# A two-layer attention block on eight cores: the order of the first stage's products, and two low parts computed by GpSimd

**Profiler page.** One profiled execution on the slowest core, in us unless ns is written; L12 is line 12 of the kernel. 1 busy time (PEld: TensorE's weight loads), 2 busy tenths in 40 slices (PEclk: granted clock), 3 DMA queues, 4 the chain that ended last, 5 costly groups with the idle time before them and its releaser, 6 DMA issues.

```text
span 353.4 us, 5403 instructions; the slowest of 8 cores (352.3 to 353.4 us)
## 1 busy us (share of the span) xinstructions
PE 343.1 (97%) x1852; PEld 234.2 (66%) x1852; DVE 264.4 (75%) x417; ACT 176.4 (50%) x422; POOL 171.2 (48%) x297
## 2 busy tenths in 40 slices
PE   8798999999999999999999999999999999999996
PEld 7665666575455556555344467788888778878775
DVE  3787666777788878677887499869994375489886
ACT  1676655544777768767766834603281332224300
POOL 0233344666777667677444424958650500148450
PEclk9999999999999999999999999999999999999999
DMA  7947000000007000000610033000012000000033
GB/s 183 326 147 239 2 1 1 2 0 0 2 0 241 0 0 3 1 2 0 237 61 1 4 106 132 0 2 0 0 29 92 3 2 0 0 2 0 0 119 121
DMA packets 5786, 18.19 MB, mean 51 GB/s; under 512 B 1024, under 2 KB 1536, under 8 KB 4864
## 3 DMA queue, kind: packets, MB, share of 16 engines
q1 hardware_dynamic: 5760, 17.86, 14.8%
HBM read 15.76 MB, written 2.10 MB: 51 GB/s over the span
## 4 chain that ended last, share of the span: by engine, by line
PE 72%; DVE 9%; issue 6%; POOL 6%; ACT 5%; DMA 2%; SPq 0%; POOLq 0%; DVEq 0%; ACTq 0%
PE fill L432 16%; PE scores L506 12%; PE scores L432 11%; PE pv_ps L432 11%; PE fill L519 8%; PE pv_ps L519 6%; POOL total L1640 4%; DVE neg_max L1079 2%; ACT probs L916 2%; DMA x_in<-in_x 2%; PE pv_ps L486 2%; PE fill L486 2%; DVE centred_t L1261 2%; PE pv_ps L689 1%; ACT centred_t L959 1%
## 5 line engine op out<-in xcount | busy, mean ns | idle before, releaser
L916 ACT ACTIVATE probs<-scores,neg_max 128x512 f32<-128x512 f32 x128 | 86.4, 688 | 52.2 <-DVE neg_max L1079 46.3
L1079 DVE TENSOR_REDUCE neg_max<-scores 128x2 f32<-128x1024 f32 x56 | 67.0, 1216 | 22.0 <-PE scores L506 22.0
L506 PE MATMUL scores<-qq,kk 64*128 64x512 f32 x384 | 53.6, 408 | 2.1 <-ACT probs L916 1.5
L506 PEld LDWEIGHTS scores<-qq,kk 64*128 64x128 f32 x384 | 33.6, 184 | 26.8 <-issue 13.4
L519 PE MATMUL pv_ps<-probs,vs 128*64 128x512 f32 x128 | 30.1, 601 | 0.2
L519 PE MATMUL fill<-probs,vs 128*64 128x512 f32 x128 | 29.8, 600 | 0.1
L1545 POOL TENSOR_TENSOR max_shift<-joint_max,neg_max 128x4 f32<-128x4 f32 x32 | 11.6, 362 | 37.8 <-DVE joint_max L1086 37.7
L1640 POOL TENSOR_TENSOR total<-tok 128x512 f32<-128x512 f32 x4 | 6.9, 1714 | 40.9 <-DVE tok L1437 28.2
L432 PE MATMUL pv_ps<-xn,wqk 128*128 128x512 f32 x96 | 26.0, 398 | 0.2 <-ACT xn L880 0.2
L916 ACT ACTIVATION_READ_ACCUMULATOR probs<-scores,neg_max 128x1 f32 x128 | 26.1, 204 | 0.0
L1571 POOL TENSOR_TENSOR vs<-v_sb,factor 128x128 f32<-128x128 f32 x64 | 24.2, 400 | 2.5
(11 more groups left out here) (200 smaller groups left out, 679.4 us busy)
## 6 DMA issues: line engine op xcount, KB each, us to landing
x_in<-in_x SPq DMA_DIRECT2D x4, 512.0 KB, 7.8
raw_qk<-in_w_qk SPq DMA_DIRECT2D x8, 256.0 KB, 11.1
wkv_raw<-in_w_kv SPq DMA_DIRECT2D x1, 2048.0 KB, 9.7
x_res<-in_x SPq DMA_DIRECT2D x4, 512.0 KB, 6.6
out<-tok SPq DMA_DIRECT2D x7, 256.0 KB, 2.4
raw_v<-in_w_v SPq DMA_DIRECT2D x1, 1024.0 KB, 12.2
raw_p<-in_w_proj SPq DMA_DIRECT2D x1, 1024.0 KB, 6.6
nf_q<-in_qidx SPq DMA_DIRECT2D x1, 1024.0 KB, 9.6
```

The lines of the kernel that those rows point to most:

```text
L506: mm = pe.matmul(s_ps[half][:, cols(h)], kk[rows, pair % 2, a, s * P:(s + 1) * P], qq[rows, pair % 2, m, cols(half)], start=(n == 0), stop ...
L916: nc.scalar.activation(probs[at][:, h, cols(half)], s_ps[half][:, cols(h)], ACT.Exp, bias=neg_max[:, at, half, h:h + 1], accum_out=row_sum ...
L1079: nc.vector.tensor_reduce(neg_max[:, k % DEEP, half, :], s_ps[half][:, :].rearrange("p (h n) -> p h n", h=2), AX_X, ALU.max, negate=True). ...
```

**Timings so far.**

| what | before |
|---|---|
| median of 3 runs | 355.22 us (355.06 to 355.37) |
| profiled execution: time, span of its slowest core | 355.27 us, 353.4 us |
| PE busy in the span | 343.1 us (97%) |
| DVE, ACT, POOL busy | 264.4, 176.4, 171.2 us |
| first 128x512 matmul of the four tiles starts | 13.29 us |
| first scores matmul starts | 27.12 us, after 0.47 us idle for DVE's qq |
| PE busy from 40 to 60 us | 20.00 of 20.00 us |
| PE busy from 100 to 200 us | 98.85 of 100.00 us |
| a low part of 128x512 on DVE (L1178) | 1.89 us for three |
| a 128x512 subtraction on POOL (L1513) | 2.55 us for two |
| the power on POOL (L1501), first and second chain | 0.70 and 1.09 us |

**Computes.**

```python
xf = x.reshape(B, C, L)
xn = _group_norm(xf, gn_w, gn_b)
qkv = jnp.einsum('oc,bcl->bol', w_qkv, xn) + b_qkv[None, :, None]
...
weight = jnp.einsum('bct,bcs->bts', q * scale, k * scale)
```

**Patch.** The spread product of the second chain stands two matmuls earlier. The two halves of chunks 2 and 3 are no longer taken in the order 4, 5, 6, 7, but 4, 6, 5, 7, with the half-0 tiles (K(0,0), Q(0,0)) finished first and the half-1 tiles behind them. GpSimd computes the low parts of pieces 2 and 3, VectorE the other six, and VectorE computes the second chain's scale and shift one low part sooner.

```diff
+SCALED_BY_DVE = (0, 4, 6, 5)
+XN_HI_ORDER = (0, 1, 2, 3, 4, 6, 5, 7)
+XN_LO_DVE = (0, 1, 4, 6, 5, 7)
+XN_LO_POOL = (2, 3)
...
@@ TensorE
-            for c in range(2):
-                prologue(three[1:], c, 0)
+            prologue(three[1:], 0, 0)
             group_spreads(1)
+            prologue(three[1:], 1, 0)
             for c in range(2):
                 prologue(three[1:], c, 1)
-            for c in range(2):
-                prologue(PROLOGUE, c, 2)
-            for c in range(2, CH):
-                for n in range(2):
-                    prologue(three, c, n)
-            prologue(three, 2, 2)
-            prologue(three[:2], 3, 2)
-            for c in range(2, CH):
-                for n in range(2):
-                    prologue([last], c, n)
-            prologue(three[2:], 3, 2)
-            for c in range(2, CH):
-                prologue([last], c, 2)
+            early, late = three[:2], [three[2], last]
+            prologue(early, 0, 2)
+            prologue(late, 0, 2)
+            prologue(early, 1, 2)
+            for n in range(2):
+                prologue(early, 2, n)
+            prologue(late, 1, 2)
+            for n in range(2):
+                prologue(early, 3, n)
+            for t in early:
+                for c in range(2, CH):
+                    prologue([t], c, 2)
+            for t in late:
+                for c in range(2, CH):
+                    for n in range(2):
+                        prologue([t], c, n)
+                for c in range(2, CH):
+                    prologue([t], c, 2)
...
@@ ScalarE
-            for n in range(4, 8):
+            for n in XN_HI_ORDER[4:]:
                 xn_high(n)
...
@@ VectorE
             xn_low(0)
+            scale_and_shift(1)
             xn_low(1)
-            scale_and_shift(1)
-            xn_low(2)
-            xn_low(3)
             xn_whole(4)
+            xn_whole(6)
+            xn_low(4)
+            xn_low(6)
             xn_whole(5)
-            xn_low(4)
-            xn_whole(6)
             xn_low(5)
-            xn_low(6)
             xn_low(7)
...
@@ GpSimd
-            pool.wait_ge(xn_lo, 8)
+            for n in XN_LO_POOL:
+                c, half = n // 2, n % 2
+                pool.wait_ge(x_scaled_act, SCALED_BY_ACT.index(n) + 1)
+                pool.wait_ge(xn_hi, XN_HI_ORDER.index(n) + 1)
+                nc.gpsimd.tensor_tensor(xn[:, LO, c, cols(half)], xn_scaled[:, c, cols(half)],
+                                        xn[:, HI, c, cols(half)].bitcast(F32), ALU.subtract).then_inc(xn_lo_pool, 1)
+
+            pool.wait_ge(xn_lo, len(XN_LO_DVE))
```

More of the change, by code:

```diff
@@ L174 @@
 SCALED_BY_ACT = (1, 2, 3, 7)
-SCALED_BY_DVE = (0, 4, 5, 6)
+SCALED_BY_DVE = (0, 4, 6, 5)
+XN_HI_ORDER = (0, 1, 2, 3, 4, 6, 5, 7)
+XN_LO_DVE = (0, 1, 4, 6, 5, 7)
+XN_LO_POOL = (2, 3)
 GN_STEPS = 9
@@ L316, in program @@
         gn_power, x_scaled, x_scaled_act, xn_hi = sem("gn_power"), sem("x_scaled"), sem("x_scaled_act"), sem("xn_hi")
-        xn_lo, warm_set = sem("xn_lo"), sem("warm_set")
+        xn_lo, xn_lo_pool, warm_set = sem("xn_lo"), sem("xn_lo_pool"), sem("warm_set")
         qk_hi, qk_split, wv_hi, wv_split, wp_hi, wp_split = (sem(n) for n in (
@@ L390, in _ @@
             sp.wait_ge(xn_hi, 8)
-            sp.wait_ge(xn_lo, 8)
+            sp.wait_ge(xn_lo, len(XN_LO_DVE))
+            sp.wait_ge(xn_lo_pool, len(XN_LO_POOL))
             sp.dma_start(raw_p[:, :, :], w_proj).then_inc(wp_loaded, 16)
@@ L448, in input_ready @@
                     if t in PROLOGUE:
-                        pe.wait_ge(xn_hi, 2 * c + half + 1)
-                        if 2 in passes:
-                            pe.wait_ge(xn_lo, 2 * c + half + 1)
+                        n = 2 * c + half
+                        pe.wait_ge(xn_hi, XN_HI_ORDER.index(n) + 1)
+                        if 2 in passes and n in XN_LO_POOL:
+                            pe.wait_ge(xn_lo_pool, XN_LO_POOL.index(n) + 1)
+                        elif 2 in passes:
+                            pe.wait_ge(xn_lo, XN_LO_DVE.index(n) + 1)
                 if t[0] in "QK":
@@ L1176, in xn_low @@
                     dve.wait_ge(x_scaled, SCALED_BY_DVE.index(n) + 1)
-                dve.wait_ge(xn_hi, n + 1)
+                dve.wait_ge(xn_hi, XN_HI_ORDER.index(n) + 1)
                 nc.vector.tensor_tensor(xn[:, LO, c, cols(half)], xn_scaled[:, c, cols(half)], xn[:, HI, c, cols(half)].bitcast(F32),
```

**Outcome.** The kernel now needs 0.76% more time.

The changed kernel takes 358.11 us (median) against 355.40 us for the kernel before in the same comparison: 1.0076 times as long, 95% interval 1.0065 to 1.0087. It is 2.7 us slower, where 1.2 us less had been forecast. (Runs in which the cores of one die ran at a much lower clock throughout, one of each kernel here and a few in the experiments, are left out of the ratios and counted in the medians.)

A forecast was written before the change was run, and what follows sets the result against it. The bound was a chain through TensorE and ScalarE closing on VectorE's split of kk and the first maximum. That maximum coming 1.0 to 1.6 us earlier, taken as 1.25, gave 354.0 us, range 353.4 to 354.9.

The forecast's parts named there:

- arrives at the end nearly whole: From 40 us on TensorE has no idle time to absorb a shift; the first maximum's gain, taken as 1.25 us, counts fully.
- then start near 18.5 instead of 19.14: Behind the second chain: ScalarE's high parts start near 18.5 us instead of 19.14, after the earlier g_var and cheaper power.
- the spread product's advance: Second chain on TensorE: spread product moves up two matmuls of 0.23 us, so g_var comes about 0.45 us sooner.
- a small gain on the power: The power, 1.09 us beside VectorE's low parts, should cost 0.1 to 0.2 less with only one low part beside it.
- its slower case (355.9 us): GpSimd's subtractions and VectorE's work slow each other; chunk 1's low parts come after 21.5, TensorE stops; chance of slower 0.06.
- until near 19.0 us: TensorE waits near 19.0 us for the low part of piece 1, with 30 matmuls left behind that wait.
- the forecast 1.0 to 1.6: First maximum, behind VectorE's split of kk: 1.0 to 1.6 us earlier, taken as 1.25 us.
- one unbroken sequence up to its last copy: ScalarE loses its 1.20 us idle before the first copy; its last copy and VectorE's kk split could move 1.6 us.
- end the four tiles near 26.0 us: TensorE ends near 26.0, or 26.5 if GpSimd is slowed; K(0,1) reaches ScalarE in time or 0.4 us late.

**Why the prediction was wrong.**

The forecast was 354.0 us (353.4 to 354.9) from 355.2; the changed kernel takes 358.11 against 355.40, 2.7 us more.

**The main cause.** GpSimd was given the low parts of pieces 2 and 3 directly behind the group norm's power, which is the moment at which VectorE computes scale and shift from that power. VectorE's two small instructions with both inputs in SBUF then each last as long as the 1.25 us subtraction that runs on GpSimd: 1.23 and 1.19 us instead of 0.16. With those two low parts put back on VectorE and all else of the change kept, the kernel took 354.30 us, 1.04 us less than before and some 3.8 less than the changed kernel. With GpSimd doing the same two low parts, but only after the shift was written, it took 354.91 us. With the two low parts moved alone, in the old order, it took 357.06 us, 1.7 more than before. The same move costs more in the new order, 3.8 us, where VectorE's low part of piece 1 stands behind the shift, TensorE waits for it in one piece and its clock falls.

The Trainium skill (SBUF — State Buffer, section "Who interferes with whom") says that a VectorE instruction with two SBUF inputs contends with a GpSimd instruction that reads SBUF, and that whoever is first holds the shared ports for its whole instruction. The trace of the changed kernel agrees: 1.23 and 1.19 us, each ending within 0.05 us of GpSimd's instruction.

**How it becomes time.** Measured from the second chain's means product to the first maximum, each on its kernel's slowest core:

| kernel | product to first maximum, us | against before | change of the time, us |
|---|---|---|---|
| before | 29.15 - 15.34 = 13.81 | | |
| the change without GpSimd's low parts | 28.04 - 15.24 = 12.80 | -1.01 | -1.04 |
| the change, GpSimd's low parts held behind the shift | 28.77 - 15.36 = 13.41 | -0.40 | -0.43 |
| the change, wait filled with products | 30.22 - 15.49 = 14.73 | +0.92 | +1.13 |
| only the move to GpSimd | 30.66 - 15.36 = 15.30 | +1.49 | +1.72 |
| the change | 32.52 - 14.91 = 17.61 | +3.80 | +2.71 |

In the first four changed kernels of the table what this stage wins or loses arrives at the end nearly whole, as forecast. In the last it does too: the slowest core had its means product 0.43 us earlier than the slowest core of before (14.91 against 15.34), and 3.80 less 0.43 is 3.37 us, as much as the profiled run took more than the profiled run of before (358.64 against 355.27). This run is the longest of the five that count in the ratio, 0.5 us above the median; what made the others shorter can't be seen, as they left no trace.

**The step that failed** is the sentence that ScalarE's high parts "then start near 18.5 instead of 19.14". It summed the spread product's advance and a small gain on the power, and kept VectorE's scale and shift at their old 0.15 to 0.16 us each. ScalarE's high parts start at 20.27, and that is 3.61 us behind the power's start instead of 1.52. The rows before did hold a warning: the power took 1.09 us beside VectorE's low parts and 0.70 alone. The prediction read this as a cost of the power, gave 0.06 to a slower kernel, and put its slower case (355.9 us) on late low parts of chunk 1; it didn't turn the question round and ask what GpSimd's 1.25 us instruction would do to VectorE's chain. The 0.1 to 0.2 us that the power was to gain did not come either: it took 1.09 us beside two low parts and 1.09 to 1.10 beside one.

**What was missing from it altogether** is the clock. The low part of piece 1 now stands behind the delayed shift, and TensorE, which was to wait for it only until near 19.0 us, idles 2.65 us in one piece. Behind that, six of eight cores show a granted clock of 0.50 to 0.79 (a mean over the stretch) from 21 to 24 us, and two keep 1.00. Those two take 14.70 and 14.72 us from the means product to the first maximum, the six 16.33 to 17.61 us. With the idle time filled by products whose results nobody uses, every core's mean clock was 0.998 or more in the profiled run and the kernel took 356.47 us, 1.64 less than the changed one. So of the 3.8 us between the changed kernel and the one without GpSimd's low parts, about 2.2 are the wait (356.47 less 354.30) and 1.6 the clock. The Trainium skill (TensorE: Matmul & The Clock Gate, section "What's actually happening") says that the clock is gated to 1.2 or 2.4 GHz by how busy TensorE has recently been; the 0.50 on core 2 from 21 to 27 us agrees.

**What held, and what did not.** The spread product comes 0.5 us sooner (1.20 instead of 1.73 us behind the means product; 0.45 was forecast). Without GpSimd's low parts ScalarE's high parts start at 18.52, where 18.5 was forecast; K(0,0)'s copy starts at 23.37 instead of 24.94, and the first maximum comes 1.1 us earlier (1.0 us counted from the means product), at the low end of the forecast 1.0 to 1.6. Two terms behind that were too good even here: ScalarE was to work in one unbroken sequence up to its last copy, but idled 0.26 us ahead of that copy and 0.49 us ahead of Q(0,1)'s, for TensorE each time; and TensorE was to end the four tiles near 26.0 us and ended at 26.44. Without the move to GpSimd the change is a gain of 1.04 us; the move of two instructions threw it away.

**What to carry to other kernels.**

Before work is moved to GpSimd, look at what VectorE does in the same microseconds: an instruction of two columns with both inputs in SBUF took as long as the GpSimd instruction beside it (1.23 us instead of 0.16), and on a chain that everything waits for such a delay comes out at the end: the chain's 2.1 us cost 1.7 us in the old order of products, and 2.2 us, without the clock's part, in the new one. Held until the chain had ended, the same GpSimd work left the kernel 0.4 us faster than before instead of 2.7 us slower. And one idle stretch of TensorE can cost more than its length: read the granted clock of every core behind it, as only some of them may have lost it, and others in the next run.

**What the runs showed of the hardware.**

- VectorE is held up by the instruction, not evenly: of three VectorE instructions of 0.15 to 0.16 us, the first and third took 1.23 and 1.19 us, and the one that met the gap between two GpSimd subtractions took 0.15.
- Both engines can be slowed, and a VectorE instruction with only one large SBUF input too: where GpSimd's subtractions were held until the shift was written, two `tensor_scalar` of 128x512 beside them took 2.94 us instead of 1.00, and GpSimd's two took 3.10 instead of 2.48. In the changed kernel VectorE's split of K(0,1), one input of which is in PSUM, took 0.75 us beside a GpSimd subtraction (at 31.85 us), and that of K(0,0) 0.75 us with GpSimd idle (at 28.57 us).
- After the same idle time of 2.65 us TensorE kept its clock on two cores, and on six it lost it, for longer on some (core 2 showed 0.50 in both stretches of 3 us behind the wait, core 7 showed 0.55 and then 0.88). Where only the low parts were moved and TensorE's waits came as 0.50, 0.54 and 0.17 us with products between them, no core of the profiled run lost clock; whether the shorter sum (1.2 us) or the pieces kept it is not shown.
